# Four-layer graph network: second halves of 39 of 98 node groups move from the last dense pass to layer 3

### What does this kernel compute?

```python
x = _layernorm(x + L0(x, edge_attr_128, src, dst, ...))
x = _layernorm(x + L1(x, edge_index, ...))           # attention
x = _layernorm(x + L2(x, edge_index, ...))           # mean over the edges of a node
x = _layernorm(x + L3(x, edge_attr_128, edge_weight, src, dst, ...))
# L3: msg = h[src] * edge_feat * bf * cut
#     node_h = segment_prod(msg, dst);  return ssp(node_h @ W3 + b3)
```

### What was edited?

Of the 97 whole groups, the 39 with `g % 5` equal to 1 or 3 are postponed. The last dense pass makes and stores only their first halves. Layer 3's block gets a second program beside its own: it loads the first halves of the postponed groups, adds the constant row, norms (all of that on ScalarE but the sum) and stores the second halves. Layer 3 keeps all its results in SBUF and issues its scatters after all gathers, once those stores have landed. The last dense pass is now unrolled in whole. In attention, 39 stores of zeros go to the second halves of the postponed groups.

```diff
+def postponed(sh):
+    return [g for g in range(sh["full"]) if g % 5 in (1, 3)]
+
+def done_at_once(sh, g):
+    return g + 1 - sum(later <= g for later in postponed(sh))
...
 # last_dense_stage
         def store(g, k, r, size):
             p, t = size
             sp.wait_ge(y_made, g + 1)
-            sp.wait_ge(y2_made, g + 1)
-            sp.dma_start(node_rows(table, g, size), both[0:p, k % 4, 0:t, :]).then_inc(stored[k], 16)
+            if g in later:
+                sp.dma_start(node_rows(table, g, size)[:, :, 0:D], y[0:p, k % 4, 0:t, :]).then_inc(stored[k], 16)
+            else:
+                sp.wait_ge(y2_made, seconds(g))
+                sp.dma_start(node_rows(table, g, size), both[0:p, k % 4, 0:t, :]).then_inc(stored[k], 16)
...
         def measure2(g, k, r, size):
             p, t = size
             s = k % 4
-            act.wait_ge(u2_made, g + 1)
+            if g in later:
+                return
+            act.wait_ge(u2_made, seconds(g))
...
 # deviation2, add, invert2 and scale2 return at once for such a group, too
...
 # attention
+            @block.sync
+            def _(sp):
+                sp.wait_ge(blank_made, 1)
+                for g in postponed(sh):
+                    sp.dma_start(node_rows(t["last"], g, (128, NT))[:, :, D:2 * D], blank[:, :, :]).then_inc(blank_stored, 16)
+                sp.wait_ge(blank_stored, 16 * len(postponed(sh)))
...
+def second_half_stage(nc, ctx, semaphore, c, sh, w, table, stored):
...
+    def sync(sp):
+        def load(i, k, r, size):
+            if reused(i, LOADS):
+                sp.wait_ge(u2_made, i - LOADS + 1)
+            sp.dma_start(h[:, k, :, :], node_rows(table, later[i], full)[:, :, 0:D]).then_inc(h_in[k], 16)
+
+        def store(i, k, r, size):
+            sp.wait_ge(y2_made, i + 1)
+            sp.dma_start(node_rows(table, later[i], full)[:, :, D:2 * D], u2[:, i % (2 * LOADS), :, :]).then_inc(stored[k], 16)
...
+        return [(0, load), (12, store)], finish
...
+    def scalar(act):
+        def measure(i, k, r, size):
...
+            for j in range(NT):
+                last = act.activation(squares[:, j, :], u2[:, i % (2 * LOADS), j, :], ACT.Square, accum_out=power[:, s, j:j + 1])
+            last.then_inc(power_made, 1)
+
+        def inverse(i, k, r, size):
+            s = i % 4
+            act.wait_ge(power_made, i + 1)
+            act.activation(log[:, s, :], power[:, s, :], ACT.Ln, bias=c["ln_eps"][:, :], scale=1.0 / D).then_inc(log_made, 1)
+            act.wait_ge(log_made, i + 1)
+            act.activation(inv[:, s, :], log[:, s, :], ACT.Exp, scale=-0.5).then_inc(inv_made, 1)
+
+        def scale(i, k, r, size):
+            s = i % 4
+            act.wait_ge(inv_made, i + 1)
+            for j in range(NT):
+                last = act.activation(u2[:, i % (2 * LOADS), j, :], u2[:, i % (2 * LOADS), j, :], ACT.Copy, scale=inv[:, s, j:j + 1])
+            last.then_inc(y2_made, 1)
+        return [(1, measure), (2, inverse), (3, scale)], None
+
+    def vector(dve):
...
+            dve.tensor_tensor(flat(u2[:, i % (2 * LOADS), :, :]), row_ps[:, :], flat(h[:, k, :, :]), ALU.add).then_inc(u2_made, 1)
+        return [(1, add)], None
...
 # layer 3: the buffer of results holds all tiles, and the scatters leave the loop
-        z, u, y = sb("z", [128, 2, GT, 128]), sb("u", [128, 2, GT, 128]), sb("y", [128, 4, GT, 128])
+    z, u, y = sb("z", [128, 2, GT, 128]), sb("u", [128, 2, GT, 128]), sb("y", [128, sh["et"], 128])
...
-                edge_rings(pool, sh, (0, gather), (5, scatter), unrolled=True)
...
+        def finish():
+            for k in range(LOADS):
+                pool.wait_ge(second_stored[k], 16 * len(range(k, len(postponed(sh)), LOADS)))
+            for g in range(groups):
+                tiles = GT if g < sh["eg"] else sh["tail_e"]
+                pool.wait_ge(y_made, g + 1)
+                pool.sem_inc(issuing, 1)
+                for at in range(g * GT, g * GT + tiles):
+                    pool.indirect_dma_start(
+                        out=halves, out_offset=bass.IndirectOffsetOnAxis(ap=store[:, at:at + 1], axis=0),
+                        in_=y[:, at, :], in_offset=None, bounds_check=last_half, oob_is_err=False).then_inc(scattered, 16)
+            pool.wait_ge(scattered, 16 * sh["et"])
+        return [(0, gather, 0)], finish
...
 # program
-                           last_dense_stage(nc, inner, inner_semaphore, c, sh, w, t["x2"], t["last"]))
+                           last_dense_stage(nc, inner, inner_semaphore, c, sh, w, t["x2"], t["last"]), unrolled=True)
             layer2_ends(nc, c, sh, t, w, o_start, own, other)
-        layer3_ends(nc, c, sh, t, w, o)
+        with stage(nc) as (inner, inner_semaphore):
+            second_stored = [inner_semaphore(f"second_stored{k}") for k in range(LOADS)]
+            nodes = dict(sh, full=len(postponed(sh)), tail_t=0, tail_p=0)
+            run_stages(nc, nodes, layer3_stage(nc, inner, inner_semaphore, c, sh, t, w, o, second_stored),
+                       second_half_stage(nc, inner, inner_semaphore, c, sh, w, t["last"], second_stored),
+                       unrolled=True, per_step=2)
```

More of the change, by code:

```diff
@@ L142, in both_groups @@
     node_most = max([lag for lag, _ in node_parts], default=0)
-    turn = 4 if edge_parts else LOADS // PER_STEP
+    turn = 4 if edge_parts else LOADS // per_step
     def step(k, r=0):
-        for i in range(PER_STEP):
+        for i in range(per_step):
             for lag, body, before in edge_parts:
@@ L151, in step @@
             for lag, body in node_parts:
[L152 removed]
+                g = k * per_step + i - lag
                 if 0 <= g < nodes:
[L154 removed]
+                    body(g + r * (turn * per_step), g % LOADS, g // LOADS + r * (turn * per_step // LOADS),
                          (128, NT) if g < sh["full"] else (sh["tail_p"], sh["tail_t"]))
@@ L161, in both_groups @@
     if node_parts:
-        steps = max(steps, -(-(nodes + node_most) // PER_STEP))
-        first = max(first, -(-(node_most + LOADS) // PER_STEP))
-        whole.append(sh["full"] // PER_STEP)
+        steps = max(steps, -(-(nodes + node_most) // per_step))
+        first = max(first, -(-(node_most + LOADS) // per_step))
+        whole.append(sh["full"] // per_step)
     turns = 0 if unrolled else max((min(whole, default=0) - first) // turn, 0)
@@ L183, in drive @@
             (edge_parts, edge_end), (node_parts, node_end) = programs
-            both_groups(engine, sh, edge_parts, node_parts, unrolled=unrolled or name == "gpsimd")
+            both_groups(engine, sh, edge_parts, node_parts, unrolled=unrolled or name == "gpsimd",
+                        per_step=per_step)
             if edge_end:
@@ L1129, in last_dense_stage, with seconds @@
     groups = sh["full"] + (1 if sh["tail_t"] else 0)
+    later = set(postponed(sh))
+    def seconds(g):
+        return done_at_once(sh, g)
     x = sb("x", [128, LOADS, NT, 128])
@@ L1228, in deviation2 @@
             p, t = size
-            act.wait_ge(power2_made, g + 1)
+            if g in later:
+                return
+            act.wait_ge(power2_made, seconds(g))
             act.activation(dev2[0:p, k % 4, 0:t], power2[0:p, k % 4, 0:t], ACT.Sqrt, bias=c["ln_eps"][0:p, :],
@@ L1246, in scale @@
                 dve.wait_ge(stored[(k + 4) % LOADS], (r * 16 if k < 4 else r * 16 + 16))
-                dve.wait_ge(u2_made, g - 3)
+                dve.wait_ge(u2_made, seconds(g - 4))
             dve.wait_ge(inv_made, g + 1)
@@ L1256, in add @@
             s = k % 4
+            if g in later:
+                return
             dve.wait_ge(y_made, g + 1)
             if reused(g, 4):
-                dve.wait_ge(y2_made, g - 3)
+                dve.wait_ge(y2_made, seconds(g - 4))
             dve.tensor_tensor(u2[0:p, s, 0:t, :], row_ps[0:p, 0:t * 128].rearrange("p (t f) -> p t f", f=D),
@@ L1265, in invert2 @@
             p, t = size
-            dve.wait_ge(dev2_made, g + 1)
+            if g in later:
+                return
+            dve.wait_ge(dev2_made, seconds(g))
             dve.reciprocal(inv2[0:p, k % 4, 0:t], dev2[0:p, k % 4, 0:t]).then_inc(inv2_made, 1)
         def scale2(g, k, r, size):
+            if g in later:
+                return
             p, t = size
@@ L1273, in scale2 @@
                 dve.wait_ge(stored[(k + 4) % LOADS], (r * 16 if k < 4 else r * 16 + 16))
-            dve.wait_ge(inv2_made, g + 1)
+            dve.wait_ge(inv2_made, seconds(g))
             for j in range(t):
@@ L1670, in _ @@
             def _(dve):
+                dve.memset(flat(blank[:, :, :]), 0.0).then_inc(blank_made, 1)
                 def weigh(g, k, r, tiles):
@@ new lines, in second_half_stage, with sb, sem, tensor @@
+def second_half_stage(nc, ctx, semaphore, c, sh, w, table, stored):
+    def sb(name, shape):
+        return ctx.enter_context(nc.sbuf_tensor("h2_" + name, shape, F32))
+    def sem(name):
+        return semaphore("h2_" + name)
```

(197 more changed lines are left out.)

171 lines of the change are left out of this document (4 added, 167 removed).

### What does the profiler show before the change?

How to read it: one execution, slowest core, us unless ns; L and a number is a source line. 1 busy time by engine, 2 the same in 40 slices (tenths; PEclk the granted TensorE clock), 3 DMA queues, 4 the chain that set the end, 5 groups by cost and what they waited for, 6 DMA issues and landing times. The chain is left out here.

```text
span 2371.2 us, 35983 instructions
## 1 busy us (share of the span) xinstructions
PE 1309.4 (55%) x7855; PEld 1028.9 (43%) x7983; DVE 1713.3 (72%) x6291; ACT 1320.8 (56%) x4345; POOL 1383.9 (58%) x1376
## 2 busy tenths in 40 slices
PE   1289999978735656367772225555489931221221
PEld 0188888868722222156661124444456521111111
DVE  7578878869919999889995638888859952444443
ACT  0089989855525555459993239999946631111111
POOL 3577777737767888100005767777006557777776
PEclk9999999989959887679995569999989965555555
DMA  7268787756511111047763338888523313222211
GB/s 245 104 200 235 238 240 236 228 154 197 169 43 44 43 43 43 10 138 244 246 221 107 94 117 295 295 293 293 217 88 117 111 66 96 73 72 67 72 59 38
DMA packets 267027, 349.30 MB, mean 147 GB/s; under 512 B 36159, under 2 KB 171395, under 8 KB 266512
## 3 DMA queue, kind: packets, MB, share of 16 engines
q1 hardware_dynamic: 224560, 261.29, 34.5%
q0 software_dynamic: 42336, 86.55, 12.3%
HBM read 184.42 MB, written 166.93 MB: 148 GB/s over the span
## 5 line engine op out<-in xcount | busy, mean ns | idle before, releaser
L1910 POOL DMA_INDIRECT x<-e_y,by_end_store_at x98 | 96.6, 986 | 330.8 <-DVE e_y L683 304.9
L1061 ACT ACTIVATE d_y<-d_u,d_shift,d_norm_inv 128x128 f32<-128x128 f32 x586 | 244.0, 479 | 0.0
L2053 POOL DMA_INDIRECT last<-e_rows,by_start_store_at x98 | 107.7, 1099 | 185.5 <-ACT e_rows L2141 151.1
L2291 PE MATMUL e_turned<-ident,e_message 128*128 128x128 f32 x98 | 26.9, 429 | 336.1 <-DVE e_product L2361 288.4
L2317 ACT ACTIVATE e_size<-e_out_ps 128x512 f32<-128x512 f32 (+1 forms) x25 | 14.7, 589 | 327.9 <-PE e_out_ps L2303 327.9
L659 DVE BATCH_NORM_STATS2 d_norm_stats<-d_u 128x6 f32<-128x128 f32 (+1 forms) x782 | 170.6, 281 | 6.8
L2291 PEld LDWEIGHTS e_turned<-ident,e_message 128*128 128x128 f32 x98 | 17.5, 217 | 342.7 <-issue 246.9
L683 DVE TENSOR_SCALAR e_y<-e_u,e_norm_moments,e_norm_inv 128x128 f32<-128x128 f32 x294 | 82.2, 360 | 115.4 <-ACT e_norm_inv L676 70.7
L1573 POOL DMA_INDIRECT at_xa<-x,by_end_own_at x98 | 130.4, 1331 | 40.7 <-issue 29.5
L1081 DVE SCALAR_TENSOR_TENSOR d_u<-d_summed,d_x 128x512 f32<-128x512 f32 x196 | 132.0, 674 | 23.2 <-PE d_summed L1027 14.3
L1047 ACT ACTIVATE d_x_t<-d_turned 128x512 f32<-128x512 f32 x196 | 114.0, 582 | 50.8 <-PE d_turned L1015 50.6
(11 more groups left out here) (451 smaller groups left out, 5514.7 us busy)
## 6 DMA issues: line engine op xcount, KB each, us to landing
d_x<-x SPq DMA_DIRECT2D x291, 256.0 KB
x<-d_y SPq DMA_DIRECT2D x194, 256.0 KB, 2.9
last<-d_both SPq DMA_DIRECT2D x97, 512.0 KB
edge_table<-so_table SPq DMA_DIRECT2D x2, 3234.0 KB
so_table<-edge_attr SPq DMA_DIRECT2D x2, 3136.0 KB
own_ends<-p_own SPq DMA_DIRECT2D x24, 256.0 KB
totals<-p_total SPq DMA_DIRECT2D x24, 256.0 KB
factors<-p_factor SPq DMA_DIRECT2D x24, 256.0 KB, 4.5
```

The source lines that it names most:

```text
L1061: last = act.activation(y[0:p, s, j, 0:128], u[0:p, s, j, :], ACT.Identity, scale=norm["inv"][0:p, s, j:j + 1], bias=shift[0:p, s, j:j + 1])
L2053: pool.indirect_dma_start(out=t["last"], out_offset=bass.IndirectOffsetOnAxis(ap=o["store_at"][:, g * GT + j:g * GT + j + 1], axis=0), in_ ...
```

### How long did it take before?

| | before |
|---|---|
| time of the runs | 2375.09 us (2373.68 to 2375.2) |
| the profiled execution | 2372.96 us, span 2371.2 us |
| PE busy | 1309.4 us (55%) |
| DVE busy | 1713.3 us (72%) |
| ACT busy | 1320.8 us (56%) |
| POOL busy | 1383.9 us (58%) |
| moved by DMA | 349.30 MB, 147 GB/s over the span |

### What was predicted before the run?

ScalarE was taken to bound the last dense pass and GpSimd layer 3. 2375 - 51 (dropped work) + 5 (transfers) + 2 (layer 3) + 3 (zeros) = 2334, less a little for VectorE: 2332 us, range 2312 to 2354.

### Did it help?

Faster: a run takes 1.8% less time than it did.

The changed kernel takes 2332.61 us (2331.58 to 2334.12) against 2375.09 us on the same chip: ratio 0.9821, 95% interval 0.981 to 0.9833, which is 42.5 us or 1.8% less. The profiled execution took 2331.58 us, with a span of 2329.8 us.

A forecast was written before the change was run, and what follows sets the result against it.

The forecast's parts named there:

- ScalarE sets the pace of the dense pass, and the dropped work is on the path: Last dense pass: ScalarE busy 98.35 of 100 us; each postponed group saves about 1.3 us, 51 us for 39 groups.
- I give back some 5 us to waits for transfers: Last dense pass: shortened stores in 512-byte pieces raise the DMA share from 0.88 to about 0.91, costing some 5 us.
- Layer 3 takes the postponed halves in beside its gathers: Layer 3: about 9 us of VectorE and ScalarE work should fit beside eight gathers of some 10.6 us, little slack.
- 0 to 3 us lost: Layer 3: GpSimd sets the pace, its indirect DMAs stay 294, scatters run without a wait; 0 to 3 us lost.
- The 39 stores of zeros in attention: Attention: 10 MB of zeros meet a stage with 43 GB/s and delay its first gathers by perhaps 3 us.
- The case for slower: Layer 3 gathers stretch to 13 us a step, +60 us; DMA-held dense pass gives only 35: about 2400 us; chance 0.04.
- a little for VectorE: VectorE's lighter load: a small unitemised gain that takes the sum from 2334 to 2332 us.

### Why the prediction came out at the measured time

The main cause is that ScalarE, which set the pace of the last dense pass, lost four squares with their sums and one square root in 39 of its 98 groups. With only that work put back on idle data the pass was 315.7 us long; without it the pass took 281.0 us. That is 34.7 us of the 42.5. The unchanged pass with its loop unrolled took 315.4 us, so the other parts of the change in the pass, less work on VectorE and shorter stores, gave nothing while ScalarE was full. Unrolling the pass gave 3.4 us of the whole time, and the new order of layer 3 some 3 to 5 us: 2.9 us when made alone (layer 3 shorter by 2.6), 3.8 in the trace of the changed kernel.

The forecast was 2332 us, and 2332.61 us was measured. The time is that close because terms that were off cancelled; point by point:

**ScalarE sets the pace of the dense pass, and the dropped work is on the path: right.** It was estimated at 1.3 us a group, 51 us in all. With the next limit out of the way (eight buffers for the stored rows) the pass went from 315.4 to 259.4 us, which is 56.0 us, or 1.44 us for each of the 39 groups. The size was 5 us too small, and the trace of the kernel before shows where:

```profile
1533.80 0.33 ACT L1217 ACTIVATE d_squares<-d_u 128x128 f32<-128x128 f32 x1
1534.09 0.32 ACT L1217 ACTIVATE d_squares<-d_u 128x128 f32<-128x128 f32 x1
...
1535.12 0.30 ACT L1230 ACTIVATE d_dev<-d_power,ln_eps 128x4 f32<-128x4 f32 x1
1535.32 0.26 ACT L1206 ACTIVATE d_squares<-d_summed 128x128 f32<-128x128 f32 x1
...
1535.57 0.27 ACT L1206 ACTIVATE d_squares<-d_summed 128x128 f32<-128x128 f32 x1
```

I had priced every square at 0.25 us, a mean over both sets. The first squares (L1206) do start 0.25 us apart, but the second ones (L1217), which are the ones dropped, 0.29. From the first of them to the next group's work it is 1.52 us, and not 1.3.

**"I give back some 5 us to waits for transfers": mis-sized, and for the wrong reason.** The loss was 281.0 - 259.4 = 21.6 us. I had sized it by the DMA share, 0.88 before and about 0.91 after, with the short pieces of 512 bytes as the cost. The share was no limit: with eight buffers it went to 0.96 at 315 GB/s. Nor were the pieces: of the 52.7 us in which VectorE waited for landing stores, 43.0 were for the whole rows and 9.6 for the stores in pieces. With the postponed groups stored in whole rows too, which is more bytes, these waits grew to 64.7 us, and the kernel took 2338.21 us. What failed is that I did not look at the ring of four store buffers. The second half of a group is made two steps before its buffer is wanted again. As the mean step shrank from 3.2 us to about 2.8 (281.0 us over 98 groups is 2.87, with the start and the end), a store had less time to land. The mean hides that it is one step that shrinks, that of a postponed group, as ScalarE's first copies at the start of the pass show:

```profile
1409.80 0.61 ACT L1215 ACTIVATE d_x_t<-d_turned 128x512 f32<-128x512 f32 x1
1411.46 0.65 ACT L1215 ACTIVATE d_x_t<-d_turned 128x512 f32<-128x512 f32 x1
1414.69 0.61 ACT L1215 ACTIVATE d_x_t<-d_turned 128x512 f32<-128x512 f32 x1
```

One step is 1.66 us and the next 3.23, so two steps in a row are mostly 4.9 us where they had been 6.4. VectorE waited 52.7 us for its stores, and 19.0 us of that came through to ScalarE. With ScalarE's work put back, and so the long step, but stores and buffers as changed, the waits were 1.0 us. The kernel before showed 3.0 us of them over three groups: the ring was already only just long enough.

The Trainium skill, page "DMA: Bandwidth & Descriptors", section "Anatomy of one DMA — SWDGE (gpsimd) path", puts the fixed part of one DMA at about 2 us, mostly the wait until the last byte is confirmed at its target, and adds bytes over 436 GB/s. By these figures of the Trainium skill, an estimate for 256 KB is 2.6 us. The trace agrees at its least (2.6 us to landing for the stores of zeros, which SyncE issued and not GpSimd) and shows 4.4 us in the median with other transfers beside them.

**The unrolled loop: left out of the sum.** It is worth 3.4 us of the whole time and 3.2 of the pass.

**Layer 3 takes the postponed halves in beside its gathers: right.** GpSimd's pace held, at 117 DMAs in 160 us against 118, with VectorE busy 117.79 and ScalarE 112.71 us of the 160. Leaving the second halves out moved layer 3 from 407.4 to 407.2 us. I had thought the step nearly full (9 of 10.6 us on both engines); busy shares of 74% and 70% left more room than that. The postponed halves are some 20 us of VectorE's and 78 of ScalarE's, as without them the two were busy 97.32 and 35.12 us of 160.

**"0 to 3 us lost" in layer 3: the wrong sign.** It became 3.8 us shorter. I had the count of 294 indirect DMAs right but took each one's cost as fixed. The scatters fell from 1113 to 992 ns in the mean, while gathers of the other ends rose from 1027 to 1132. From the first to the last of the 294, GpSimd's DMA records and the gaps between them took 402.4 us before and 395.6 in the changed kernel, 6.8 less; after the last one 11.8 us remained instead of 8.7, which takes 3.1 back. Moving the scatters behind the gathers without anything postponed made layer 3 2.6 us shorter, so the order gives the larger part. The records of over 1.25 us, nearly one in each group, stay 25 and 23 in number; those of 1.04 to 1.14 us fall from 30 to 9. What lengthens a record was not tried by a run.

**The 39 stores of zeros in attention: 3 us expected, nothing measured.** The pass began at 1398.2 us in both traces.

**The case for slower, a 13 us step in layer 3 and a dense pass that gains only 35 us: its second half nearly came about.** The pass gained 37.6 us in all. Its first half did not: 24.5 groups of gathers took from 1922.4 to 2191.2 us, 11.0 us each.

In sum, against the terms of the forecast, in the spans of the two traces: the dense pass gave 37.6 us where 46 had been put, 8.4 too few, loop and all. Everything else, layer 3, the zeros and a little for VectorE, had been put at 3 us lost and came to 4.3 gained (3.8 and 0.5), 7.3 better. The spans differ by 41.4 us, as ScalarE's first copy of the pass came 0.5 us later, and the medians by 42.5.

### What carries over to other kernels?

When work is taken from the engine that sets the pace, look next at every ring that the step turns, and at small waits on it: 3.0 us in three waits became 52.7 us in 59 once the mean step was a tenth shorter. Where only some steps get shorter, take the shortest run of them, not the mean. A DMA share near 0.9 doesn't say that the transfers are the limit; a wait for a buffer is told from a wait for bandwidth by making the ring longer, which here was worth another 21.6 us. Work moved into a stage that another engine paces can be nearly free where busy shares leave room: 39 groups of it cost 0.2 us here.

### What did the runs show of the hardware that was not expected?

The granted clock of TensorE in the same stretch of the pass was 1.00 (2.4 GHz) in the kernel before, 0.89 in the changed kernel and 1.00 with eight buffers, though TensorE was equally busy in the last two (66.30 and 66.21 us of 100). In the changed kernel it did 450 matmuls in that time and with eight buffers 504. A share below 1.00 means that part of the stretch ran at the lower level of 1.2 GHz. In the 200 us around it TensorE's longest single wait for ScalarE's copies was 3.0 us in the changed kernel, against 1.8 us in the kernel before and 1.5 us with eight buffers. Whether these longer waits made the clock fall wasn't tried, and it is not on the path, since ScalarE sets the pace.

A record of an indirect DMA on GpSimd is not a constant. Most take 0.98 to 1.03 us. About one in each group of edges takes 1.31 to 1.80, and always beside the same two operations of VectorE that read two tensors of SBUF, the scan and the product of the messages. Where a long record starts during the scan, it ends 0.79 to 0.82 us after the scan's end, in all 33 cases of the two kernels. For example the scan of 2127.29 us ends at 2128.58 and the indirect DMA of 2127.57 at 2129.37. An indirect DMA that began at 2110.48 us, 0.18 us ahead of a scan, took 0.98. That VectorE holds the DMA's issue up is the likely reading; no run without the scan was made.
